# The low half of the attention: subtracted by VectorE behind the pixel sum, or by GpSimd

### Which function is being tuned?

```python
def _L0_conv_ref(feats, bases):                  # layer 0; x: (16, 512, 64, 64), K = 64 bases
    f = feats.reshape(B, C, H * W)
    b = broadcast(_l2norm(bases, axis=1))
    for _ in range(3):
        attention = softmax(einsum('bcn,bck->bnk', f, b), axis=2)
        attention_normed = _l1norm(attention, axis=1)
        b = _l2norm(einsum('bcn,bnk->bck', f, attention_normed), axis=1)
    return einsum('bck,bnk->bcn', b, attention)

def reference(x, ...):
    x = x + _L0_conv_ref(_gn(x), bases)
    # layer 1: 3x3 depthwise conv, BN, ReLU, prune; 1x1 conv, BN, ReLU, prune
    x = x + _L1_conv_ref(_gn(x), ...)
    return x
```

### What was edited?

The GpSimd program no longer takes the low half of each group; the VectorE program does, in a new helper `attn_low`, called after each `total`. The waits and the semaphore signalled are the same, and so are the operands.

```diff
@@ gpsimd, body
                 for s in range(STAGES):
-                    for g in range(NG):
-                        n = s * NG + g
-                        pool.wait_ge(ahi_ok, nth(ahi_ok, b, n + 1))
-                        pool.tensor_tensor(a_hl[:, g * GRP:(g + 1) * GRP, 1, :], attn[g % 2],
-                                           a_hl[:, g * GRP:(g + 1) * GRP, 0, :],
-                                           ALU.subtract).then_inc(alo_ok, 1)
                     pool.wait_ge(n2_ok, nth(n2_ok, b, s + 1))
                     pool.tensor_tensor(rt, n2, half_c, ALU.pow).then_inc(rt_ok, 1)
@@ vector
+            def attn_low(b, n, g):
+                dve.wait_ge(ahi_ok, nth(ahi_ok, b, n + 1))
+                dve.tensor_tensor(a_hl[:, g * GRP:(g + 1) * GRP, 1, :], attn[g % 2],
+                                  a_hl[:, g * GRP:(g + 1) * GRP, 0, :], ALU.subtract).then_inc(alo_ok, 1)
@@ vector, body
                 total(b, 0, 0)
+                attn_low(b, 0, 0)
                 take_block(b, 25)
...
                 total(b, 1, 1)
+                attn_low(b, 1, 1)
                 softmax(b, 2, 2)
...
                             normalise(b, s * NG + g - 1, g - 1)
                             total(b, s * NG + g - 1, g - 1)
+                            attn_low(b, s * NG + g - 1, g - 1)
```

### Where does the old version spend its time?

The page is one execution under the profiler, slowest core; times in us unless marked ns, Lnnn a source line. Parts: engine busy times, 40 slices in busy tenths (PEclk is TensorE's granted clock), DMA queues, the critical chain, the costliest instruction groups (busy, mean ns, idle before and its releaser), DMA issues.

```text
span 768.1 us, 12975 instructions; the slowest of 8 cores (750.6 to 768.1 us)
## 1 busy us (share of the span) xinstructions
PE 662.4 (86%) x5423; PEld 339.4 (44%) x5423; DVE 525.2 (68%) x811; ACT 435.4 (57%) x531; POOL 246.4 (32%) x158
## 2 busy tenths in 40 slices
PE   0337889899999999999987978989899999999994
PEld 0316847363223444444434773755333444444441
DVE  3889575483459898978559785627679898942222
ACT  1466432221237897778865942212346898769774
POOL 2333020223045768430210412112354768430000
PEclk9966999998569999999998999999999999999998
DMA  8701000031440200022236110004360000003322
GB/s 250 251 0 56 3 1 4 1 108 57 142 134 1 110 0 1 2 109 110 90 130 220 55 58 2 3 2 166 116 213 1 1 0 1 1 0 110 111 111 109
DMA packets 17101, 54.49 MB, mean 71 GB/s; under 512 B 2794, under 2 KB 2834, under 8 KB 15634
## 3 DMA queue, kind: packets, MB, share of 16 engines
q1 hardware_dynamic: 16464, 53.50, 20.4%
q10 hardware_dynamic: 578, 0.15, 0.1%
HBM read 35.82 MB, written 17.83 MB: 70 GB/s over the span
## 4 chain that ended last, share of the span: by engine, by line
PE 40%; DVE 32%; issue 11%; ACT 10%; DMA 4%; POOL 2%; DVEq 0%; ACTq 0%; POOLq 0%
PE banks L1266 14%; DVE banks L899 9%; PE banks L1245 8%; PE banks L1164 4%; DVE feat L940 4%; PE banks L1211 3%; PE banks L1223 2%; PE banks L1222 2%; PE banks L1199 2%; DVE bn_s L753 2%; PE banks L1180 2%; DVE work L821 2%; DVE small L814 2%; DMA pad<-x 2%; DVE small L804 2%
## 5 line engine op out<-in xcount | busy, mean ns | idle before, releaser
L1245 PE MATMUL banks<-pad,diag 128*128 128x512 f16 x864 | 194.3, 383 | 7.5 <-ACT work L585 7.4
L899 DVE SCALAR_TENSOR_TENSOR banks<-feat,taps,banks 128x1008 f32<-128x1008 f32 (+3 forms) x144 | 181.0, 1265 | 13.0 <-PE banks L1245 9.6
L1266 PE MATMUL banks<-pix,w 128*128 128x512 f16 x768 | 170.3, 383 | 0.0
L1245 PEld LDWEIGHTS banks<-pad,diag 128*128 128x128 f16 x864 | 82.7, 98 | 112.1 <-ACT work L585 10.6
L1266 PEld LDWEIGHTS banks<-pix,w 128*128 128x128 f16 x768 | 75.5, 99 | 89.6 <-issue 3.0
L489 POOL TENSOR_TENSOR pix<-work,pix 128x1024 f16<-128x1024 f32 x32 | 68.3, 2134 | 53.7 <-ACT pix L593 53.4
L468 POOL TENSOR_TENSOR pad<-feat,pad 128x1024 f16<-128x1024 f32 x32 | 67.2, 2109 | 28.5 <-ACT pad L572 27.5
L435 POOL TENSOR_TENSOR att<-work,att 128x512 f16<-128x512 f32 x24 | 27.8, 1156 | 135.0 <-ACT att L642 135.0
L601 ACT ACTIVATE att<-banks,c,i 128x512 f32<-128x512 f32 x64 | 49.0, 773 | 35.2 <-PE banks L1266 20.2
L1164 PE MATMUL banks<-b_hl,feat 128*128 128x64 f16 x1728 | 63.7, 193 | 1.1 <-DVE b_hl L844 0.7
L1164 PEld LDWEIGHTS banks<-b_hl,feat 128*128 128x128 f16 x1728 | 60.1, 98 | 3.2 <-DVE b_hl L844 2.7
(11 more groups left out here) (166 smaller groups left out, 932.5 us busy)
## 6 DMA issues: line engine op xcount, KB each, us to landing
stage<-x SPq DMA_DIRECT2D x32, 512.0 KB, 4.7
y<-feat SPq DMA_DIRECT2D x64, 256.0 KB, 2.6
pad<-x SPq DMA_DIRECT2D x3, 2048.0 KB, 8.7
stage<-x SPq DMA_DIRECT2D x2, 2048.0 KB, 8.4
stage<-x SPq DMA_DIRECT2D x2, 1024.0 KB, 9.0
att<-x SPq DMA_DIRECT2D x1, 2048.0 KB, 19.9
feat<-x SPq DMA_DIRECT2D x1, 2048.0 KB, 21.1
pix<-L_conv_pw_w SPq DMA_DIRECT2D x1, 1024.0 KB, 15.2
```

What stands on the lines that cost most here:

```text
L899: dve.scalar_tensor_tensor(acc, plane[:, top + dy:end + dy, left + dx:right + dx], taps[:, t, k:k + 1], acc, ALU.mult, ALU.add).then_inc(t ...
L1245: ins = mm(o, diag[:, t % 2, ws, k, :], img16[:, xs, r:r + ROWS // 2, k % 3:k % 3 + WW], start=(k == 0 and ws + xs == 0), stop=(k == PE_TA ...
L1266: ins = mm(pw_ps[n], w16[:, t, ws, u * P:(u + 1) * P], hid[:, j, t, hs, :], start=(t == 0 and ws + hs == 0), stop=(t == T - 1 and ws == 1))
```

### How fast was the old version?

| | |
|---|---|
| time before, median of 3 runs | 766.33 us (763.63 to 769.77) |
| profiled execution, its span on the slowest core (core 0) | 768.1 us |
| profiled execution, median span of the cores of each die | 753.3 and 754.1 us |
| PE busy | 662.4 us (86%) |
| DVE busy | 525.2 us (68%) |
| ACT busy | 435.4 us (57%) |
| POOL busy | 246.4 us (32%) |
| chain that ended last, shares | PE 40%, DVE 32%, issue 11%, ACT 10%, DMA 4%, POOL 2% |

### What was expected?

VectorE's queue was taken to pace the groups, with the serial basis update behind it: 1.5 us later in each of six stages is 9 us, and 766.3 + 9 = 775 us, range 769.5 to 781 in 8 of 10 cases.

### Did it help?

New time over old: 1.0145, so slower.

| | before | changed |
|---|---|---|
| time, median | 765.86 us (763.63 to 769.77) | 778.32 us (775.88 to 795.00) |
| ratio, with its 95% interval | | 1.0145 (1.0083 to 1.0207) |
| the profiled execution's own time | 769.77 us | 778.56 us |
| its span on the slowest core | 768.1 us | 776.8 us |
| median span of the cores of each die | 753.3 and 754.1 us | 768.9 and 763.2 us |

Four runs each. The ratio leaves out the 795.00 us run, in which one die ran disturbed; by the ratio the change costs 11.1 us (0.0145 x 765.86). It is slower, clear of no change, by somewhat over 1%.

A forecast was written before the change was run, and what follows sets the result against it.

The forecast's parts named there:

- The price of one subtract: In VectorE's queue, one 128x512 subtract was estimated at 0.65 us, from VectorE's own passes over 128x512.
- strongest way to no slowdown: Subtract on VectorE takes only 0.35 us; fourth group ready at 143.5, 0.3 us later than before; time 768 us.
- The third group 1.0 us later, the fourth 1.5: In each attention stage, TensorE begins the third group's basis update 1.0 us later and the fourth group's 1.5 us later.
- Six stages in full, 9 us: The basis update is serial, so its 1.5 us delay is paid in full in all six attention stages: 9 us.
- The shorter hop: Per subtract, VectorE takes 0.65 us instead of GpSimd's 1.16; this gain was already in the estimated delays.
- The clock: Longer TensorE pauses between groups could lower the granted clock, 1.00 through these stages; the range's upper end allows for it.

### Why was the prediction right, and what it left out?

**The main cause.** VectorE paces the groups of a softmax stage and its queue has no gaps there. Three subtracts put in ahead of the fourth group's scaling, and the fourth behind its pixel sum, start the last update of the basis 1.38 us later, and everything up to the next stage hangs on it. Measured over the six stages of a core, that is 8.2 us (sum of the medians of the eight cores), of the 11.1 us by which the kernel became slower. Two runs close it from both sides: with only the fourth group's subtract on VectorE the kernel took 765.57 us (ratio 1.0000) and the last update started 21.98 us behind the new basis, as before; with the subtracts left on GpSimd and a 0.68 us maximum put into VectorE's queue instead, it started 1.58 us later.

**The price of one subtract** was estimated at 0.65 us: it took 0.68 and held the queue for 0.60. The prediction's strongest way to no slowdown, a subtract of 0.35 us, is ruled out.

**The third group 1.0 us later, the fourth 1.5:** measured 0.96 and 1.38. The prediction summed four subtracts to 2.6 us and rounded up; three held the queue for 1.8 us and the fourth was done 0.68 us after its start, 2.5 us in all.

**Six stages in full, 9 us:** 8.2 us measured. No stage had slack, the first one of each image with its interleaved copies included (1.38 and 1.30 us).

**The shorter hop.** The subtract fell from 1.16 to 0.68 us, and the prediction counted this as already contained in the sum. With the fourth subtract alone left on GpSimd the last update started another 0.29 us later: so much did the hop give back per stage.

**The clock.** The prediction allowed for a lower clock in the stages, from the longer pauses between the updates. That step missed: in the first image's second and third stage no core of the changed kernel had a drop of the clock, the updates took 1.90 us as before, and the queue alone accounts for the 8.2 us of the stages. (With an extra subtract of 1.42 to 1.46 us in VectorE's queue and GpSimd's left in place the clock did fall there: behind a pause of 1.97 us an update took 3.22 us.) The drop that costs time came 1.8 us into the first image's reconstruction, where TensorE had just paused 1.42 us in both kernels, and on the cores that had it for long it stretched that phase from 24.4 to between 33.0 and 37.6 us. With 13 filler matmuls in the pause instead of 8 it was gone on all eight cores: 768.20 us for the changed kernel and 759.12 us for the kernel before, 9.1 us apart. In the plain kernels the profiled executions differ by 8.8 us (778.56 against 769.77), with the same 37.6 us phase on the slowest core of each. The ratio's 11.1 us is more than that by 2.3 us; that fits with the slowest core having a short or no stretch in some runs of the kernel before. Four of eight cores had a long stretch in the profiled execution of the changed kernel, one of eight before, one of eight with only the fourth subtract on VectorE, two of eight with the extra subtract beside GpSimd's. The spans on record say a little more. With the pause filled no core spanned more than 759.3 us in the kernel before, nor more than 767.3 us in the changed one, in ten executions each; without the filling, 44 of 312 core spans of the kernel before (39 executions, 11 of them with no such core) and 8 of 24 of the changed kernel (3 executions) were longer than that. That hints at more frequent stretches with the change. Three executions are too few to call it shown, and the pause ahead of the stretch is the same 1.42 us, so whether the change makes it more frequent stays open.

**The predicted time,** 775 us in 769.5 to 781, held 778.32. The stages alone would have made 774 us of the 765.86 before; the rest is not of the stages, and the part that was looked into goes with the clock. That the total came out within 3.3 us owes something to luck, as the 37.6 us phase stood on the slowest core in both profiled executions and so nearly cancelled.

### What carries over to other kernels?

A move of work from an idle engine to a faster one is priced at the place where it joins the queue: here 24 operations became 41% shorter (0.68 for 1.16 us) and the kernel 1.4% slower, since three of every four stood ahead of the operation that everything waited for; as the last of a stage the same move cost nothing. When adding to VectorE's queue, look at what GpSimd runs at that moment and how many SBUF operands the new operation has. Before reading a difference of 1%, compare the phases core by core: a core at half clock in one phase hides or makes up such a difference.

### What did the runs show of the hardware?

A subtract of 128x512 with two SBUF operands took 0.68 us on VectorE alone and 1.42 to 1.46 us when it started within GpSimd's subtract, ending about 0.55 us behind that one; a maximum over the same tile, with one operand, took 0.68 us in the same position.

A pause of TensorE of 1.42 us was followed, on some cores and in some executions, by 24 to 37.6 us at the 1.2 GHz level (on one core by a short drop alone), though TensorE was busy 14.55 of 15.00 us meanwhile; with the pause at 0.34 us no core of the four kernels with five more filler matmuls there had it. Why the others with the same pause did not drop, and what ends such a stretch, no run here shows.
